# Four graph layers on one core: row counts and ranks taken under the first layer, and the last sorted tile in an update of its own

### What does this kernel compute?

```python
x = layernorm(x + relu(adj @ (x @ kernel) + bias))
d = rsqrt(sum(adj, 1) + 1e-6)
x = layernorm(x + d[:, None] * (adj + I) * d[None, :] @ (x @ weight))
x = layernorm(x + x @ W_self + (adj @ x / clip(sum(adj, 1), 1)) @ W_neigh)
s, m = x @ msg_w[:, :D].T, x @ msg_w[:, D:].T
agg = einsum('ijd,ij->id', gelu(s[:, None] + m[None] + msg_b), adj)
h = gelu(concat([x, agg]) @ upd_w.T + upd_b) + x
x = layernorm(x + layernorm(h) * ln_w + ln_b)
```

### What was edited?

The non-zeros are counted from the transposed tiles as they land: ScalarE writes each tile's signs in bf16, GpSimd adds up the first nine, VectorE the last seven and then both sums; TensorE sums the partitions by 16 small matmuls (`count_columns`) and broadcasts the counts by two pairs of matmuls (`broadcast_counts`), all within the first layer. VectorE builds the keys between its layer norms. Every key is then compared with all 1920 keys by one engine, ScalarE for nine columns and VectorE for six, and each column of ranks is scattered when it is there. The second load of the rows, the broadcast of the keys within the second layer and TensorE's wait for the ranks are gone. Tiles 0 and 1 are packed ahead of the second layer's norms, 2 to 4 ahead of the third's, 5 behind them; in the fourth layer the next tile packed is the sixth one on. The last update is split into one of tiles 12 to 14 and one of tile 15, and the scatter of the update before them moves from behind the last tile's gathers to ahead of them. Below `NS` is 15, `T` 16, `N` 2048, `HW` 1024, `CW` 512.

```diff
...
 FIRST = [sum(WIDTH[:g]) for g in range(NGROUPS)]
-FIRST_LATE = 4
-KEYS_AFTER = 5
+FIRST_LATE = 6
+RA = 9
+SP0, SP1 = 9, 10
 NS = T - 1
-KW = [HW, NS * P - HW]
+RANKED = [k for i in range(RA) for k in ((RA + i, i) if RA + i < NS else (i,))]
...
 XR = 8
-UPDATES = [(4, 0, 4), (8, 4, 8), (12, 8, 12), (T - 1, 12, T)]
-SCATTER_AFTER = [7, 11, T - 1, T - 1]
+UPDATES = [(4, 0, 4), (8, 4, 8), (12, 8, 12), (T - 2, 12, T - 1), (T - 1, T - 1, T)]
+SCATTER_AFTER = [7, 11, T - 2, T - 1, T - 1]
...
                     sp.dma_start(X[:, TC:, :], xr[:, TC:, :]).then_inc(s_x, 16)
-            for t in range(1, T):
-                if t >= 3:
-                    sp.wait_ge(s_plus, t - 2)
-                sp.dma_start(pack_in[:, t % 2, :], adjS[t * P:(t + 1) * P, :]).then_inc(s_nat[t % 2], 16)
-            sp.wait_ge(s_plus, T - 2)
-            sp.dma_start(pack_in[:, 0, 0:N // QV], adjV).then_inc(s_vin, 16)
+            sp.wait_ge(s_kb, H)
+            sp.dma_start(pack_in[:, 1, 0:N // QV], adjV).then_inc(s_vin, 16)
...
             pl.sem_inc(s_const, 1)
+            for J in range(1, SP0):
+                pl.wait_ge(s_sg, J + 1)
+                if J > 1:
+                    pl.wait_ge(s_sgp, J - 1)
+                pl.tensor_tensor(signs[:, :], signs[:, :], sign_in[(J - 1) % 3], ALU.add).then_inc(s_sgp, 1)
...
             def load_rows(t):
-                if t == 1:
-                    pl.wait_ge(s_plus, T - 1)
-                elif t == 2:
-                    pl.wait_ge(s_plus, T)
-                    pl.wait_ge(s_pfree, 1)
-                else:
+                if t > 1:
                     pl.wait_ge(s_pfree, t - 1)
-                pl.indirect_dma_start(pack_in[:, t % 2, :], None, adjS, by_row(perm[:, t - 1:t])).then_inc(s_pin[t % 2], 16)
+                b = (t + 1) % 2
+                pl.indirect_dma_start(pack_in[:, b, :], None, adjS, by_row(perm[:, t - 1:t])).then_inc(s_pin[b], 16)
...
                 take_rows(k)
-            pl.wait_ge(s_rank, 1)
-            for k in range(NS):
+            for n, k in enumerate(RANKED):
+                pl.wait_ge(s_rank, n + 1)
                 pl.indirect_dma_start(order, by_row(rank_i[:, k:k + 1]), ids[:, k, :], None).then_inc(s_order, 16)
+            pl.wait_ge(s_pld, 16)
+            pl.tensor_scalar(perm[:, :], ids[:, :, 0], 0.0, float(N - 1), ALU.max, ALU.min).then_inc(s_perm, 1)
             pl.wait_ge(s_perm, 1)
-            for t in range(1, 3):
-                load_rows(t)
-            for k in range(2, QG * H):
-                take_rows(k)
-            for t in range(3, 5):
-                load_rows(t)
+            load_rows(1)
+            load_rows(2)
+            take_rows(2)
+            load_rows(3)
+            take_rows(3)
+            load_rows(4)
+            load_rows(5)
...
                                               by_row(jslot[:, FIRST[g] + k:FIRST[g] + k + 1])).then_inc(s_gath[g % RING], 16)
-                if t + 5 < T:
-                    load_rows(t + 5)
+                if t + 6 < T:
+                    load_rows(t + 6)
...
             act.dma_start(msgb_col[:, :], msg_b.rearrange("a d -> d a")).then_inc(s_w, 16)
-            counted = [0]
-            def count_signs(t):
-                if t:
-                    act.wait_ge(s_nat[t % 2], 16 * ((t + 1) // 2))
+            ring = 0
+            for J in range(T):
+                act.wait_ge(s_adjT[J], 16)
+                if J == 0:
+                    dst = signs[:, :]
+                elif J == SP0:
+                    dst = signs1
                 else:
-                    act.wait_ge(s_vin, 16)
-                w = N if t else N // QV
-                if counted[0]:
-                    act.wait_ge(s_plus, counted[0])
-                counted[0] += 1
-                act.activation(signs[:, 0:w], pack_in[:, t % 2, 0:w], ACT.Sign, accum_out=plus[:, t:t + 1]).then_inc(s_plus, 1)
+                    dst = sign_in[ring % 3]
+                    if ring >= SP0 + 2:
+                        act.wait_ge(s_sgd, ring - SP0 - 1)
+                    elif ring >= 3:
+                        act.wait_ge(s_sgp, ring - 2)
+                    ring += 1
+                act.activation(dst, adjT_sb[:, J, :], ACT.Sign).then_inc(s_sg, 1)
...
             copy_Y(0, 0)
-            count_signs(1)
             copy_Y(0, 1)
-            count_signs(2)
-            count_signs(3)
             act.wait_ge(s_rs, 1)
-            act.activation(row_sum[:, :], psS[1][:, 0:T], ACT.Copy).then_inc(s_rowsum, 1)
+            act.activation(row_sum[:, :], psS[0][:, 0:T], ACT.Copy).then_inc(s_rowsum, 1)
...
             roots(0)
-            count_signs(4)
+            cast_part(0, 0)
             copy_Y(0, 2)
-            count_signs(5)
+            cast_part(0, 1)
             roots(1)
-            count_signs(6)
+            cast_part(0, 2)
             copy_Y(0, 3)
-            count_signs(7)
+            cast_part(1, 0)
             roots(2)
-            count_signs(8)
-            count_signs(9)
+            cast_part(1, 1)
             roots(3)
-            for t in range(10, T):
-                count_signs(t)
-            count_signs(0)
-            for k in range(2):
-                cast_parts(k)
-            act.wait_ge(s_kb, 1)
-            for k in range(NS):
-                if k >= 2:
-                    act.wait_ge(s_arank, k - 1)
-                o = k % 2 * HW
-                act.activation(signs[:, o:o + KW[1]], psB[1][:, 0:KW[1]], ACT.Sign, bias=keycol[:, k:k + 1], scale=-1.0,
-                               accum_out=above[:, 1, k:k + 1]).then_inc(s_arank, 1)
+            act.wait_ge(s_kb, H)
+            for k in range(RA):
+                if k:
+                    act.wait_ge(s_arank, k)
+                act.activation(signs[:, 0:NS * P], key_bc[:, P:N], ACT.Sign, bias=keycol[:, k:k + 1], scale=-1.0,
+                               accum_out=above[:, k:k + 1]).then_inc(s_arank, 1)
+                if k == 0:
+                    cast_part(1, 2)
+            for i in range(3):
+                cast_part(2, i)
...
                 copy_XT2(k)
-                if k + 2 < QG * H:
-                    cast_parts(k + 2)
+                if k < 3:
+                    cast_part(3, k)
...
                     dve.wait_ge(s_X, k + 1)
+                    if behind:
+                        behind(c)
...
                 dve.wait_ge(s_packed, t + 1)
+            def add_signs(J):
+                dve.wait_ge(s_sg, J + 1)
+                if J > SP1:
+                    dve.wait_ge(s_sgd, J - SP1)
+                nc.vector.tensor_tensor(signs1, signs1, sign_in[(J - 2) % 3], ALU.add).then_inc(s_sgd, 1)
...
                     link(ins)
+                if J - 2 >= SP1:
+                    add_signs(J - 2)
             ins.then_inc(s_accall, 1)
+            for J in range(T - 2, T):
+                add_signs(J)
+            dve.wait_ge(s_sgp, SP0 - 1)
+            dve.wait_ge(s_sgd, T - SP1)
+            nc.vector.tensor_tensor(signs[:, :], signs[:, :], signs1, ALU.add).then_inc(s_sgadd, 1)
...
                 return ins
-            norms(0, relu_add, scaled=True)
-            dve.wait_ge(s_plus, T - 1)
-            nc.vector.scalar_tensor_tensor(out=keycol[:, :], in0=plus[:, 1:T], scalar=float(N), in1=rid[:, :],
-                                           op0=ALU.mult, op1=ALU.add).then_inc(s_key, 1)
+            def make_keys(c):
+                if c == 0:
+                    dve.wait_ge(s_cols, 1)
+                    nc.vector.tensor_copy(plus[P - GV:, 0:1], psS[1][P - GV:, T:T + 1])
+                    link(nc.vector.tensor_copy(plus[:, 1:T], psS[1][:, T + 1:2 * T]))
+                    nc.vector.scalar_tensor_tensor(out=keycol[:, :], in0=plus[:, 1:T], scalar=float(N), in1=rid[:, :],
+                                                   op0=ALU.mult, op1=ALU.add).then_inc(s_key, 1)
+                elif c <= H:
+                    h = c - 1
+                    dve.wait_ge(s_half, c)
+                    nc.vector.scalar_tensor_tensor(out=key_bc[:, h * HW:(h + 1) * HW], in0=psB[1][:, :], scalar=float(N),
+                                                   in1=row_ids[:, h * HW:(h + 1) * HW], op0=ALU.mult, op1=ALU.add).then_inc(s_kb, 1)
+            norms(0, relu_add, scaled=True, behind=make_keys)
+            dve.wait_ge(s_key, 1)
+            dve.wait_ge(s_kb, H)
+            for k in RANKED:
+                if k >= RA:
+                    link(nc.vector.tensor_scalar(rank_junk[:, 0:NS * P], key_bc[:, P:N], keycol[:, k:k + 1], 0.0,
+                                                 ALU.is_gt, ALU.add, accum_out=above[:, k:k + 1]))
+                    nc.vector.tensor_scalar(rank_i[:, k:k + 1], above[:, k:k + 1], 0.0, float(NS * P - 1),
+                                            ALU.max, ALU.min).then_inc(s_rank, 1)
+                else:
+                    dve.wait_ge(s_arank, k + 1)
```

(94 more changed lines are left out.)

### What does the profiler show before the change?

The page is one execution under the profiler, slowest core; times in us unless marked ns, Lnnn a source line. Parts: engine busy times, 40 slices in busy tenths (PEclk is TensorE's granted clock), DMA queues, the critical chain, the costliest instruction groups (busy, mean ns, idle before and its releaser), DMA issues.

```text
span 668.7 us, 6309 instructions
## 1 busy us (share of the span) xinstructions
PE 425.3 (64%) x1555; PEld 241.1 (36%) x1570; DVE 480.0 (72%) x1534; ACT 352.2 (53%) x629; POOL 348.3 (52%) x394
## 2 busy tenths in 40 slices
PE   6999995979999979955544636336065434345340
PEld 2445444446445564523332413224032213223230
DVE  2882533947598465687649698989888999899842
ACT  0006565381032126967864939558295665668660
POOL 4001001407242006777777777777777777777721
PEclk9998896999999969986775858697586777588975
DMA  9996684100513013551163233133233333222200
GB/s 341 411 417 223 242 298 173 32 1 6 166 31 126 5 49 116 148 151 52 51 44 126 56 114 118 51 120 118 63 106 119 117 120 90 92 56 71 56 21 17
DMA packets 30081, 78.82 MB, mean 118 GB/s; under 512 B 8501, under 2 KB 18346, under 8 KB 24154
## 3 DMA queue, kind: packets, MB, share of 16 engines
q0 software_dynamic: 13264, 39.14, 20.5%
q1 hardware_dynamic: 15472, 38.73, 15.6%
q10 hardware_dynamic: 1306, 0.53, 0.3%
HBM read 72.94 MB, written 5.37 MB: 117 GB/s over the span
## 4 chain that ended last, share of the span: by engine, by line
POOL 21%; DVE 21%; ACT 19%; PE 16%; issue 15%; DMA 7%; SPq 0%; POOLq 0%; DVEq 0%; ACTq 0%
POOL adjT_sb L494 14%; PE ps L1020 12%; ACT adjT_sb L665 6%; DVE cpos L799 5%; DVE adjT_sb L931 4%; DVE cand L796 4%; ACT adjT_sb L688 4%; DMA pack_in<-in_adjS 4%; PE psB L1020 3%; POOL rows_by_rank L456 2%; DMA xs<-in_adj 2%; ACT signs L605 2%; ACT signs L535 2%; ACT adjT_sb L671 1%; POOL xs L423 1%
## 5 line engine op out<-in xcount | busy, mean ns | idle before, releaser
L494 POOL DMA_INDIRECT adjT_sb<-msg_dst_rows,jslot x263 | 256.9, 977 | 127.0 <-issue 78.6
L1020 PE MATMUL psB<-parts,sel_bf 128*128 128x512 bf16 x241 | 91.6, 472 | 164.2 <-DVE adjT_sb L931 160.8
L665 ACT ACTIVATE adjT_sb<-adjT_sb 128x1024 f32<-128x1024 f32 x128 | 141.4, 1140 | 67.9 <-DVE adjT_sb L931 67.9
L931 DVE SCALAR_TENSOR_TENSOR adjT_sb<-adjT_sb,psB 128x1024 f32<-128x1024 f32 x128 | 151.1, 1218 | 27.4 <-ACT adjT_sb L665 27.0
L1020 PE MATMUL ps<-adjT_sb,X 128*128 128x512 f32 x256 | 116.4, 612 | 6.7 <-DMA adjT_sb<-in_adjT 6.7
L1020 PE MATMUL ps<-adjT_sb 128*128 128x128 f32 (+1 forms) x526 | 88.9, 323 | 30.5 <-ACT adjT_sb L671 30.5
L1020 PEld LDWEIGHTS ps<-adjT_sb 128*128 128x128 f32 x526 | 88.0, 239 | 47.1 <-issue 34.0
L1020 PEld LDWEIGHTS psB<-parts,sel_bf 128*128 128x128 bf16 x256 | 17.5, 104 | 214.2 <-DVE adjT_sb L931 210.4
L688 ACT ACTIVATE adjT_sb<-ident,wslot 128x128 f32<-128x128 f32 x233 | 74.1, 387 | 0.0
L1020 PEld LDWEIGHTS ps<-adjT_sb,X 128*128 128x128 f32 x256 | 49.5, 197 | 64.9 <-issue 64.9
L944 DVE TENSOR_TENSOR adjT_sb<-adjT_sb 128x512 f32<-128x512 f32 (+3 forms) x72 | 46.1, 643 | 33.4 <-DMA adjT_sb<-msg_dst_rows,jslot 29.5
(11 more groups left out here) (138 smaller groups left out, 525.7 us busy)
## 6 DMA issues: line engine op xcount, KB each, us to landing
adjT_sb<-in_adjT SPq DMA_DIRECT2D x16, 1024.0 KB, 8.1
pack_in<-in_adjS SPq DMA_DIRECT2D x15, 1024.0 KB, 4.8
adjT_sb<-msg_dst_rows,jslot POOLq DMA_INDIRECT x263, 2.5
xs<-in_adj POOLq DMA_DIRECT2D x16, 128.0 KB, 3.6
node_rows<-adjT_sb SPq DMA_DIRECT2D x4, 512.0 KB, 3.3
msg_dst_rows<-adjT_sb SPq DMA_DIRECT2D x16, 64.0 KB
node_rows<-X SPq DMA_DIRECT2D x4, 256.0 KB, 3.6
X<-in_x SPq DMA_DIRECT2D x1, 768.0 KB, 7.4
```

Of the source, the lines that this page charges most:

```text
L494: pl.indirect_dma_start(edge[:, g % RING, k, :], None, table, by_row(jslot[:, FIRST[g] + k:FIRST[g] + k + 1])).then_inc(s_gath[g % RING], 16)
L665: act.activation(gel[:, h, :], dT[:, h * HW:(h + 1) * HW], ACT.Gelu, bias=sT[:, bass.ds(col, 1)] if not isinstance(col, int) else sT[:, co ...
L931: nc.vector.scalar_tensor_tensor(out=junk[:, h, :], in0=gel[:, h, :], scalar=1.0, in1=psB[h][:, :], op0=ALU.mult, op1=ALU.mult, accum_out= ...
L1020: return nc.tensor.matmul(out_, l, r, start=start, stop=stop)
```

### What were the times without the change?

| | us |
|---|---|
| time, median of 3 runs (lowest to highest) | 670.77 (669.35 to 671.75) |
| the profiled execution's own time | 670.57 |
| its span in the trace | 668.7 |
| busy: TensorE, VectorE, ScalarE, GpSimd | 425.3, 480.0, 352.2, 348.3 |
| first gather of the fourth layer starts | 252.95 |
| mean granted TensorE clock, as a share of full speed | 0.822 |

### What did the forecast say?

TensorE was taken to set the pace up to the first gather, GpSimd from there on. Sum: 670.8 - 13 (earlier first gather) - 1.3 (row load) + 7 (end) = 663.5 us, range 656 to 671.

### What happened to the run time?

Change in run time: +4.2%.

The changed kernel takes 697.78 us (median of 4 runs, 695.96 to 700.82) against 670.06 us for the kernel before beside it. The ratio is 1.0422, with a 95% interval of 1.0368 to 1.0475: it is slower by 28 us, where 663.5 was forecast. The profiled execution took 700.82 us, with a span of 699.0.

What follows compares the result with a forecast made beforehand.

Steps and rivals of the forecast that it cites:

- The step that failed: Up to the first gather: 18.4 us removed, about 5 us taken back in all, first gather about 13 us earlier.
- some sign adds on VectorE: First layer: sign adds listed among the added work, with no size of their own, within about 5 us taken back.
- The removal: Second layer: TensorE's 7.85 us key wait, 6.54 us broadcast and 3.98 us rank wait go, 18.4 us.
- this path: Before the second layer's norms: ranks, row order, two packs and a cast look tight; about 5 us back in all.
- The queue: Fourth layer: GpSimd is a queue, 1.26 us per indirect DMA whatever VectorE does; idle only 0.3 us between issues.
- One row load less: Fourth layer, GpSimd's queue: one row load fewer gives 1.3 us.
- The end: After tile 14's gathers: 6.5 us wait plus four scatters of 1.26, about 7 passing on; loses about 6 to 8 us.
- The slack: End of the kernel: the last sums waited for VectorE anyway, so only about 7 us of GpSimd's delay passes on.
- The split update: Last update: two chains in series take 4.5 us longer, less 3.8 for three scatters no longer behind the last.
- The rival named for "slower": Whole kernel: layers gain only 6 us, the end loses 12, giving 675 us; chance of slower 0.12.

### Why was the prediction wrong?

**The main cause.** The change makes VectorE and GpSimd add over the same stretch, and there they hold each other up. VectorE's add of a 128x2048 f32 tile takes 2.29 us alone and GpSimd's bf16 sign add 4.07; overlapped, each takes about 6.0. ScalarE's signs wait for these adds, the first layer's first copy stands behind the last sign, and it came at 81.9 us instead of 55.2. With all sign adds on VectorE it came at 63.1, and the kernel took 677.7 us instead of 697.8 (ratios to the kernel before of 1.0133 and 1.0422): some 19 of the 28 us. The overlap is not all of it. Even alone, in a run that held VectorE's row adds back (706.3 us), GpSimd's eight adds last until 57.2 us (72.0 in the changed kernel), while VectorE needs 1.23 us for the same add. And with one engine the copy is still 7.9 us later than before, because the signs ahead of it wait for VectorE's adds. No run put the copy ahead of the last signs in ScalarE's list.

The Trainium skill, page "SBUF — State Buffer", section "Who interferes with whom", says that a VectorE `tensor_tensor` with both inputs in SBUF contends with GpSimd's reads, and calls the pair of ports that the two share an exclusive lock. The trace agrees: 2.29 and 4.07 us turn into 6.0 each, nearly their sum. The eight GpSimd adds could have been priced by that rule ahead of time. In the profile before, GpSimd's `tensor_tensor` of 128x1024 f32 took 2.12 us, so an estimate for twice the width is 4.2; with VectorE's row add of 2.29 that is 6.5 us for a pair and 52 us for eight.

**The step that failed.** The forecast was: the second layer sheds 18.4 us of waits and broadcast, about 5 come back "in all", and the first gather starts 13 us earlier. It came 25.7 us later. The adds were named ("some sign adds on VectorE") but not priced, GpSimd's eight not at all, nor who waits for them. From the traces, the 25.7 are:

- +26.8 us until the first copy (55.15 to 81.92);
- +5.7 from there to the second layer's first matmul (27.0 before, 32.7 after). TensorE had nothing to do from 57.2 to 82.65, and by 62 us its clock was granted at 0.50 of full speed, the lower level of 1.2 GHz. The projections of the first chunk took 2.08 us at that clock, against 1.16 before. Taken row by row, some 4.1 of the 5.7 are slower matmuls in the first and third chunks; the other 1.5 are the new small and wide matmuls with their waits;
- -6.8 from there to the first gather (170.8 before, 164.0 after). The 18.4 us did go, but a new wait of 13.5 us at the second layer's first copy took most of it back.

**The removal, rightly sized, was not the gain.** With the sign adds on VectorE and the old end the kernel took 665.8 us, a ratio of 0.9952 (0.9918 to 0.9985), and even then the first gather stood at 256.5 us, not ahead of 252.95. Ranks, row order and two packs now have to be done ahead of the second layer's norms, and VectorE started those norms only at 157 us, right behind pack 1. ScalarE's copy stood behind a cast as well. In the changed kernel that cast waited 21.7 us for its rows, whose load GpSimd issued only at 157.5 us, behind the row order and two row loads. With the cast moved back (661.7 us), the second layer got 5 us shorter and the first gather came at 252.8, level with before, but VectorE's norms still started at 156.8. The forecast called this path tight and gave it, with all else, 5 us; it is the next limit.

**The queue was right.** Gathers on GpSimd set the fourth layer's pace: nearly all its idle time up to tile 14's last gather is still the 0.3 us between issues. The stretch got 4.9 us shorter (1.3 forecast). One row load less is 1.3 of it, as forecast, and the 256 gathers took 2.0 us less in all (968 ns each against 976); why they did, no run shows.

**The end was right in its mechanism and mis-sized.** The forecast had GpSimd waiting 6.5 us for tile 12's update ahead of tile 15's gathers, plus four scatters of 1.26, with "about 7" passing on. The wait was 7.7 us and all of it passed on: with only that scatter put back behind the last gathers the kernel took 684.5 us, and its trace is 12.6 us shorter behind tile 14's gathers. The slack that was to take some 4.5 us of it, VectorE being late at the end, had gone: with the whole old end put back (one last update, and the scatter behind the last gathers), VectorE's last sum waited 1.45 us for the gathered rows, and the stretch took 39.9 us, 5.7 less than before the change. The two packs that had left VectorE there are the likely reason, but no run put them back. The split update, forecast at about +0.7 net, cost 2.8 us by the traces, which the times don't resolve. So the new end cost 15.4 us against the old one, of which the earlier VectorE hid 5.7. With the old end alone the kernel took 683.9 us, a ratio of 1.0221, some 13 us less than the changed kernel.

The rival named for "slower" had the layers still gaining 6 us and the end losing 12, 675 us in all. Against the kernel before the end lost 9.5 us, and the layers lost 25.7 instead of gaining.

### What carries over to other kernels?

Before work is given to an idle engine, look at what its neighbour does in the same stretch: two adds that ran together took 6.0 us each here, 2.3 and 4.1 apart, and VectorE alone was done with all adds earlier than the two engines together. Price every new instruction ahead of a critical copy in the list of the engine that copies, with the buffers it waits for, and not only the waits that a change removes. In a queue that sets the pace, an instruction that waits for a late result belongs behind the work that is ready.

### Not expected of the hardware

- A record's duration can hold waiting: VectorE's row adds show 6.0 us of busy time beside GpSimd's adds and 2.29 without them, and no wait is shown between them. A busy share of 9 tenths, as VectorE's at 52 to 87 us, is then no measure of the work done.
- VectorE's layer-norm scaling (`tensor_scalar`, four of 128x128 f32) took 1.12 us in the kernel before, and 2.5 to 3.0 us in the kernel after where it met GpSimd's 2.1 us subtraction of 128x1024 or 32x1024 f32.
